# Expert answers by ScalarE, a spread blend, and GpSimd operations behind each answer scatter

**Trace summary.** How to read it: one execution, slowest core, us unless ns; L and a number is a source line. 1 busy time by engine, 2 the same in 40 slices (tenths; PEclk the granted TensorE clock), 3 DMA queues, 4 the chain that set the end, 5 groups by cost and what they waited for, 6 DMA issues and landing times. The chain is left out here.

```text
span 871.2 us, 14784 instructions
## 1 busy us (share of the span) xinstructions
PE 674.4 (77%) x4287; PEld 503.0 (58%) x4287; DVE 603.0 (69%) x1650; ACT 398.8 (46%) x989; POOL 293.4 (34%) x307
## 2 busy tenths in 40 slices
PE   4999867814889379328995978999988859999990
PEld 2999834713767258227874756565656444456660
DVE  4797578748598612286677556799894868886785
ACT  3211334715834123264434344677765534557770
POOL 1374134730000256300100000355540666746561
PEclk9999969966999779768996699899997959999995
DMA  9999901320100131319005540222211112225325
GB/s 296 220 351 188 171 19 52 86 65 0 49 1 0 10 37 24 109 43 412 3 2 101 130 134 25 59 77 76 77 38 27 46 53 69 81 60 151 86 63 148
DMA packets 91726, 79.32 MB, mean 91 GB/s; under 512 B 9617, under 2 KB 86044, under 8 KB 91136
## 3 DMA queue, kind: packets, MB, share of 16 engines
q1 hardware_dynamic: 80160, 63.88, 29.7%
q0 software_dynamic: 7072, 12.40, 5.4%
q10 hardware_dynamic: 4416, 2.10, 1.0%
HBM read 42.85 MB, written 33.78 MB: 88 GB/s over the span
## 5 line engine op out<-in xcount | busy, mean ns | idle before, releaser
L2548 DVE TENSOR_REDUCE work<-banks 128x2 f32<-128x512 f32 x128 | 83.5, 681 | 16.2 <-PE banks L2539 15.7
L3750 POOL DMA_INDIRECT ys<-work,back_to x78 | 77.9, 999 | 45.7 <-issue 21.7
L3587 PE MATMUL banks<-weights,work 128*128 x156 | 82.8, 615 | 1.3 <-issue 0.8
L2539 PE MATMUL banks<-work 96*128 96x256 bf16 x256 | 51.0, 285 | 12.4 <-DVE work L2548 7.7
L1210 POOL DMA_INDIRECT g<-rows,back_to x16 | 15.3, 957 | 125.4 <-DVE back_to L1935 113.4
L3600 PEld LDWEIGHTS banks<-consts,work 128*128 128x128 f32 x156 | 19.9, 147 | 63.7 <-DVE work L3698 31.0
L3610 PE MATMUL banks<-weights,work 128*128 x312 | 52.7, 294 | 1.2 <-DVE work L3709 1.0
L2952 PE MATMUL banks<-work 99*128 99x256 bf16 x256 | 51.7, 287 | 1.6 <-issue 1.6
L3600 PE MATMUL banks<-consts,work 128*128 128x128 f32 x156 | 33.3, 297 | 15.7 <-DVE work L3687 9.8
L3610 PEld LDWEIGHTS banks<-weights,work 128*128 128x128 f32 x312 | 43.0, 199 | 3.8 <-issue 2.1
L3067 ACT ACTIVATE tT<-banks 128x512 f32<-128x512 f32 x64 | 36.9, 597 | 14.3 <-PE banks L2952 14.1
(11 more groups left out here) (558 smaller groups left out, 1979.1 us busy)
## 6 DMA issues: line engine op xcount, KB each, us to landing
xs<-zero SPq DMA_DIRECT2D x1, 8775.0 KB, 69.0
weights<-in_w SPq DMA_DIRECT2D x1, 6668.0 KB, 19.5
weights<-in_w SPq DMA_DIRECT2D x1, 4569.5 KB, 30.3
work<-xs SPq DMA_DIRECT2D x62, 64.5 KB
weights<-in_r SPq DMA_DIRECT2D x1, 2950.5 KB, 26.1
xs<-zero SPq DMA_DIRECT2D x1, 2580.0 KB, 27.7
work<-xs SPq DMA_DIRECT2D x39, 65.0 KB
weights<-in_w SPq DMA_DIRECT2D x1, 2124.5 KB, 12.1
```

Source lines behind the costliest of these rows:

```text
L2539: ins = pe.matmul(ps[:, r * NS:(r + 1) * NS], q[0:self.ROWS, h * NS + r * 128:h * NS + r * 128 + 128], k[0:self.ROWS, h * NS:(h + 1) * NS] ...
L2548: v.tensor_reduce(self.mxb[:, 2 * h:2 * h + 2], self.n.bank(bank).rearrange("p (r n) -> p r n", r=2), AX, ALU.max, negate=True).then_inc(* ...
L3587: pe.matmul(self.mid(t), self.hT[t % 4], w1[:, bass.ds(off * 4, 512)], start=True, stop=True).then_inc(*self.prod1.up())
L3750: g.indirect_dma_start(ys[:, :], bass.IndirectOffsetOnAxis(ap=n.back_to[:, t:t + 1], axis=0), self.yb[t % self.RETURNS], None, bounds_chec ...
```

**Timings so far.**

| what | value |
|---|---|
| median of 3 runs | 870.27 us (867.99 to 875.21) |
| the profiled execution: its own time | 872.48 us |
| the profiled execution: its span | 871.2 us |
| busy, share of the span: TensorE | 674.4 us, 77% |
| VectorE | 603.0 us, 69% |
| ScalarE | 398.8 us, 46% |
| GpSimd | 293.4 us, 34% |
| mean granted TensorE clock, of full speed | 0.886 |

**Task.**

```python
# mixer of the last layer
blended  = ls1 * ((1 - alpha) * ssm_out + alpha * attn_out)
moe_out  = moe(layernorm(x + blended, ln2_g, ln2_b), Wg, W1, W2, W3)   # top 2 of 8
step_output = x + blended + ls2 * moe_out
accumulated = accumulated + weight * step_output        # 3 steps, the same rows each time
...
return accumulated + x
# feed-forward of the last layer
h = _swiglu(t @ w1 + b1)        # x_glu * sigmoid(1.702 * x_glu) * (x_lin + 1), clipped at 7
y = h @ w2 + b2
acc = acc + we[:, None] * y     # top 2 of 8
...
g = silu(x + moe(x))
x = x + s * g
```

**Change tried.**

- The feed-forward answers are made by ScalarE, `act_y`, a scaled copy out of PSUM. Their bias comes from a matmul with three bf16 rows of `answer_bias`, which GpSimd prepares once, earlier in the kernel. VectorE still makes the mixer's answers.
- The gate's early operations, 32 on VectorE, become 48 on GpSimd, one behind each answer scatter from tile 16 on.
- In the first 16 answer tiles GpSimd waits, after every fourth scatter, for the scatters to land.
- In the heads the blend and its statistics are placed in other steps; the eight rows of the first mixer group are normalised by GpSimd alone (before: six on VectorE, two on ScalarE), and the count of earlier tiles is made by two matmuls and a scan on VectorE instead of nine matmuls.

```diff
@@ class ConvWeights
+    def answer_bias(self):
+        n, g, G = self.n, self.gpsimd, self.G
+        rest, parts, ident = n.r3["mlp2_b"][0:3, :], n.answer_bias, self.c["ident"]
+        taken = (self.c["digit_sum"][0:3, 0:1], ident[0:3, 2:3])
+        g.tensor_scalar(rest, rest, LastExperts.ALPHA, None, ALU.mult).then_inc(*G.up())
+        for mask in taken:
+            ...
+            g.tensor_tensor(rest, rest, parts, ALU.subtract).then_inc(*G.up())
+        ...
+        n.answer_bias_made = G.now()
@@ class HeadsSoftmax
-            if s == 114:
+            if s == 113:
                 self.mix.pe_turn(0, 0, [h.mx.at(127)])
-            if s == 117:
+            if s == 116:
                 self.mix.pe_turn(0, 1, [self.mix.copied.at(0)])
...
-            if s >= 41 and (s - 41) % 16 in (0, 2) and s < 128:
-                self.blend.early((s - 41) // 16 * 2 + (s - 41) % 16 // 2)
-            if s in (132, 134):
-                self.blend.early((s - 108) // 2)
-            if s >= 92:
-                take(factors, 1 if s < 108 else 2)
+            if s >= 30 and (s - 30) % 16 in (0, 2):
+                self.blend.early((s - 30) // 16 * 2 + (s - 30) % 16 // 2)
+            if s >= 82:
+                take(factors)
             if s >= 120:
                 take(choose, 5)
-            if s >= 124:
+            if s >= 125:
                 take(gates, 2)
-            if s >= 126:
+            if s >= 127:
                 take(place, 3)
...
-            if s == 112:
-                self.mix.act_rows(0)
-            if s in (115, 118):
-                self.mix.act_turned(0, (s - 115) // 3)
+            if s in (114, 117):
+                self.mix.act_turned(0, (s - 114) // 3)
...
         for w in range(8):
-            some(1)
-            if w >= 2:
-                blend.rows(w - 2)
-            some(4)
+            some(3)
+            if w >= 1:
+                blend.rows(w - 1)
+            some(2)
             blend.base(w)
             if w < 6:
                 values(w + 2)
-        blend.rows(6)
+            if w == 6:
+                self.mix.pool_rows(0)
@@ class MixRoute
+    def pool_rows(self, g):
+        n, p = self.n, self.gpsimd
+        p.wait_ge(*self.factors.at(g))
+        for t in range(*self.GROUPS[g]):
+            p.tensor_scalar(n.t1[:, t, :], n.s[:, t, :], n.v[4][:, t:t + 1], n.v[5][:, t:t + 1], ALU.mult, ALU.add).then_inc(*self.rows_p.up())
...
     pe_prefix:
+        if g == 0:
+            flat = marks[:, 0:8, :].rearrange("p t e -> p (t e)")
+            pe.matmul(self.n.bank(1)[:, 0:64], self.c["before"], flat, start=True, stop=True)
+            pe.matmul(self.n.bank(1)[:, 64:128], self.c["ones"], flat, start=True, stop=True).then_inc(*self.summed.up())
+            return
@@ class LastExperts
-    FFN, TILES, RETURNS, AHEAD = 39, 78, 28, 3
+    FILLED = 16
+    FFN, TILES, RETURNS, AHEAD, SPACED = 39, 78, 28, 3, 16
...
     pe_second:
+        if self.ffn(m):
+            pe.matmul(self.y_bank(m), self.n.bf16_ones[0:3, :].bitcast(BF16)[:, 0:128], self.n.answer_bias[:, bass.ds(self.pe_off[m], 128)],
+                      start=True, stop=False)
         for f in range(2):
             ins = pe.matmul(self.y_bank(m), ...
-                            start=(f == 0), stop=(f == 1))
+                            start=(f == 0 and not self.ffn(m)), stop=(f == 1))
...
+    def act_y(self, m):
+        a = self.scalar
+        self.free_answer(a, m)
+        a.wait_ge(*self.prod2.at(m))
+        a.activation(self.yb[m % self.RETURNS], self.y_bank(m), ACT.Copy, scale=1.0 / self.ALPHA).then_inc(*self.y.up())
...
     dve_y:
-        if self.ffn(m):
-            v.scalar_tensor_tensor(out=self.yb[m % self.RETURNS], in0=self.y_bank(m), scalar=1.0 / self.ALPHA,
-                                   in1=n.r3["mlp2_b"][:, bass.ds(self.dve_off[m], 128)], op0=ALU.mult, op1=ALU.add).then_inc(*self.y.up())
...
     pool:
+        early = self.gate.early()
         for t in range(self.TILES):
...
             g.indirect_dma_start(ys[:, :], ...
+            if t < self.SPACED and t % 4 == 3:
+                g.wait_ge(*self.returned(t // 2 - 1))
+                g.wait_ge(*self.returned(t // 2))
+            if t >= self.FILLED:
+                take(early)
@@ class FfnGate
-    def early(self, t):
-        n, v = self.n, self.vector
-        v.scalar_tensor_tensor(out=n.s[:, t, :], in0=n.s[:, t, :], scalar=n.wsum[:, t:t + 1], in1=n.xn[:, t, :], op0=ALU.mult,
-                               op1=ALU.add).then_inc(*self.early_made.up())
-        if t == 0:
-            v.wait_ge(*self.sent)
-        v.tensor_scalar(n.t1[:, t, :], n.r3["ls2"], n.wsum[:, t:t + 1], None, ALU.mult).then_inc(*self.early_made.up())
+    def early(self):
+        n, p, G = self.n, self.gpsimd, self.G
+        p.wait_ge(*self.sent)
+        for t in range(NT):
+            s, t1, w = n.s[:, t, :], n.t1[:, t, :], n.wsum[:, t:t + 1]
+            p.tensor_scalar(s, s, w, None, ALU.mult).then_inc(*G.up())
+            yield
+            p.wait_ge(*G.now())
+            p.tensor_tensor(s, s, n.xn[:, t, :], ALU.add).then_inc(*self.early_made.up())
+            yield
+            p.tensor_scalar(t1, n.r3["ls2"], w, None, ALU.mult).then_inc(*self.early_made.up())
+            yield
```

More of the change, by code:

```diff
@@ L101 @@
           ("rope_cos", 256), ("rope_sin", 256), ("rot2", 128), ("rope2", 256), ("iota8", 8), ("iota320", 8),
-          ("tile_start", 40), ("scan_mask", 128), ("digits", 8), ("digit_sum", 128), ("digit_first", 8), ("row_id", 16), ("iota128", 128)]
+          ("tile_start", 40), ("scan_mask", 128), ("scan_mask8", 64), ("digits", 8), ("digit_sum", 128), ("digit_first", 8), ("row_id", 16), ("iota128", 128)]
 W0 = [("q", 128), ("k", 128), ("lepe", 384), ("qkv", 384), ("out", 128), ("router", 8), ("q_b", 1), ("k_b", 1),
@@ L204, in __init__ @@
         self.norm_factor = sb("norm_factor", [P, 4, NT])
+        self.answer_bias = sb("answer_bias", [P, 4 * C])[0:3, :].bitcast(BF16)
         self.banks = nc.alloc_psum_tensor("banks", [P, 8 * 512], F32)
@@ L2754, in pool @@
             g.tensor_tensor(n.w3[w], n.w3[w], n.r3["ls1"], ALU.mult).then_inc(*self.made.up())
+        self.answer_bias()
         yield
+    def answer_bias(self):
[4 more added lines that the diff above has]
+        for mask in taken:
+            g.wait_ge(*G.now())
+            g.tensor_copy(parts, rest).then_inc(*G.up())
+            g.wait_ge(*G.now())
+            g.tensor_scalar(parts, parts, mask, None, ALU.mult).then_inc(*G.up())
+            g.wait_ge(*G.now())
+            g.tensor_tensor(rest, rest, parts, ALU.subtract).then_inc(*G.up())
+        g.wait_ge(*G.now())
+        g.tensor_copy(parts, rest).then_inc(*G.up())
+        n.answer_bias_made = G.now()
 class Gates3(Stage):
@@ L3201, in setup @@
         self.turned, self.copied, self.sent = n.sig("turned"), n.sig("turned_out_a"), n.sig("sent_2", 16)
-        self.gated = self.top
+        self.gated, self.rows_p = self.top, n.sig("norm_gained_p")
         self.marks = [a[:, 0:9, :] for a in (n.chosen, n.tie)]
@@ L3209, in row @@
     def row(self, t):
-        return self.rows_a.at(t // 3) if t % 3 == 2 else self.rows_d.at(t - t // 3)
+        if t < 8:
+            return self.rows_p.at(t)
+        return self.rows_a.at((t - 8) // 3) if t % 3 == 2 else self.rows_d.at(t - 9 - (t - 9) // 3)
+    def pool_rows(self, g):
[3 more added lines that the diff above has]
+            p.tensor_scalar(n.t1[:, t, :], n.s[:, t, :], n.v[4][:, t:t + 1], n.v[5][:, t:t + 1], ALU.mult, ALU.add).then_inc(*self.rows_p.up())
     def sent_done(self):
@@ L3382, in dve_place_group @@
         v.wait_ge(*self.summed.at(g))
-        v.tensor_tensor(at, ps[:, 0:8, :], grow(self.bases[g], 8), ALU.add).then_inc(*D.up())
-        v.tensor_tensor(self.bases[g + 1], ps[:, 8, :], self.bases[g], ALU.add).then_inc(*D.up())
+        if g == 0:
+            tot, incl = (n.k8[i][:, T, :].rearrange("p t e -> p (t e)") for i in (5, 7))
+            v.tensor_copy(tot.rearrange("p (e t) -> p e t", t=8),
+                          n.bank(1)[:, 64:128].rearrange("p (t e) -> p e t", e=E)).then_inc(*D.up())
+            v.tensor_tensor(at, n.bank(1)[:, 0:64].rearrange("p (t e) -> p t e", e=E), grow(self.bases[0], 8), ALU.add).then_inc(*D.up())
+            v.wait_ge(*D.now())
+            v.tensor_tensor_scan(incl, self.c["scan_mask8"], tot, 0.0, ALU.mult, ALU.add).then_inc(*D.up())
+            v.wait_ge(*D.now())
+            v.tensor_tensor(tot, incl, tot, ALU.subtract).then_inc(*D.up())
+            v.tensor_tensor(self.bases[1], incl.rearrange("p (e t) -> p e t", t=8)[:, :, 7], self.bases[0], ALU.add).then_inc(*D.up())
+            v.wait_ge(*D.now())
+            v.tensor_tensor(at, at, tot.rearrange("p (e t) -> p t e", t=8), ALU.add).then_inc(*D.up())
+        else:
+            v.tensor_tensor(at, ps[:, 0:8, :], grow(self.bases[g], 8), ALU.add).then_inc(*D.up())
```

(44 more changed lines are left out.)

**Forecast.** GpSimd's scatters were taken to end last: 729 us start, 755 after 16, 829 after 48 with operations, last start 846 against about 853.7 before. So 7 us of the 9 us tile and 2 to 3 us heads gains remain: 863 us, range 855 to 871.

**Effect.** The kernel now needs 1.8% more time.

The changed kernel takes 889.11 us (median of 10 runs, 882.17 to 896.77) where the kernel before, on the same chip, takes 871.28 us (866.96 to 877.12). The ratio, taken without the two runs of the changed kernel that were over 1.5% above its fastest, is 1.0184, 95% interval 1.0148 to 1.022: about 16 us slower. Predicted were 863 us with a range of 855 to 871.

The account below looks back on a forecast made before the run.

Parts of the forecast that it names:

- GpSimd ends last: Expert loop's end: GpSimd starts its last scatter at 846 us against 844 for the answers, so 7 us are gained.
- a second path that should have gained 9 us: Feed-forward tiles, VectorE's path: 31 tiles of the loop save 0.3 us each, 9 us.
- The price of an operation behind a scatter: GpSimd, answer scatters from tile 16 on: about 0.35 us an operation, 1.55 us with its scatter, 48 times.
- its first answer: GpSimd, start of the answer scatters: expected at about 729 us, before the change 731.6 us.
- a landing wait: GpSimd, first 16 answer scatters: four waits of 1.6 us instead of the usual 0.3, ending at 755 us.
- the last scatter would start at 846 us: GpSimd, end of the expert loop: thirteen more scatters at 1.28 us after 829 us, against about 853.7 before.
- The prediction's strongest case for the other side: GpSimd: each operation costs its full 0.7 us, 48 times 0.4 us more, end about 882 us; slower by over 1% 0.07.
- Feed-forward tiles at 1.8 us: Expert loop: VectorE sets the pace at 2.1 us a tile and loses 0.284 us, giving 1.8 us a tile.
- one short bias matmul a tile: TensorE, feed-forward tiles: the change adds this matmul; the prediction gave it no price.
- The heads' gain of 2 to 3 us: Attention heads: six row operations of 0.384 us leave VectorE and TensorE's prefix shrinks, 2 to 3 us.

**Why the prediction was wrong.**

The forecast was 7 us faster; the kernel became 16 us slower. The mechanism was named, that GpSimd ends last and could eat the gain, but its terms were too small, and a second path that should have gained 9 us lost.

**The main cause: GpSimd's additional work.** In the changed kernel the gate's early operations stand on GpSimd, one behind each answer scatter. With only the gate's early operations put back on VectorE the kernel took 881.5 us, ratio to the kernel before 1.0105 instead of 1.0184, 6.9 us of the 16, and GpSimd waits for answers again as it did before the change. With only the waits for every fourth scatter to land removed, GpSimd passes from its first answer scatter to its last in 131.1 us instead of 135.3 (ratio 1.0132, not clear of the changed kernel's by itself). In the changed kernel GpSimd works from its first answer scatter at 733.1 us to its last at 868.4 with no pause over 0.35 us except the four landing waits; the end of the kernel follows 17.7 us after the start of the last scatter, 17.2 before the change.

**The price of an operation behind a scatter** is the step that failed. The prediction took 0.35 us for an operation, half of what a two-input operation on twice the columns costs, and set 1.55 us for a scatter with its operation. Measured: 1.85 us, over 48 scatters 14 us more, which alone turns the forecast of 863 us into 877. The operations took 0.67, 0.51 and 0.70 us in the mean, and the multiplications by one number per partition were dearer than the two-input sum. A single multiply-add on VectorE is two operations on GpSimd, so that there were 48 such prices and not 32; the prediction had counted them so. Two smaller terms went the same way: GpSimd reached its first answer 4 us later than forecast, and a landing wait took 2.3 us instead of 1.6, 3 us in all four. The forecast said the last scatter would start at 846 us; it started at 868.4. The prediction's strongest case for the other side, an operation at its full 0.7 us and an end at 882 us, had the right mechanism and too small a chance, 0.07 for slower by over 1%. Its own price, 1.95 us for a scatter with its operation, was higher than the 1.85 measured; it lacked the smaller terms, which is why the end came later still.

The Trainium skill's GPSIMD Engine Reference, section "Engine selection", prefers VectorE for elementwise work and calls GpSimd about twice as slow with two inputs and roughly at line rate with one. The trace agrees on the choice, but not on the second half: the one-input multiplication by `ls2` took 0.70 us on GpSimd behind a scatter and 0.29 us on VectorE in the kernel before, a ratio of 2.4. In a row of eight, without scatters between, GpSimd's one-input operations started 0.44 us apart and the like ones on VectorE before the change took 0.38 in the mean, which is nearer to line rate.

**Feed-forward tiles at 1.8 us** failed as well: they took 2.2. The prediction read VectorE, busy for 51.8 of 60 us, as the pace setter, and subtracted its answer's 0.284 us. In the same 60 us TensorE was busy for 54.6, so VectorE was not even the busier one. The stretch from the turn of tile 9 to that of tile 45, in which feed-forward tiles pass, shows what the answers were worth. With the early operations on VectorE and the bias matmul left out, ScalarE's answers passed it in 73.5 us; with the answers on VectorE it was 73.8. Nothing was gained, since VectorE then waits 8.1 us instead of 1.3 for TensorE's first product. The order of the program and these waits suggest a ring: first product, VectorE's sum and product, turn, second product, a later first product. VectorE's answer fits into the wait of that ring, and taking it away changes nothing. The bias matmul lies on TensorE, which had little idle time to give: called "one short bias matmul a tile" and given no price, it made TensorE busy for 75.8 of 78.3 us instead of 67.4 of 73.6. It cost 4.7 us over this stretch, and in time 6.8 us (ratio 1.0105 with it, 1.0027 without), once the early operations were off GpSimd.

**The heads' gain of 2 to 3 us** cannot be read off the time. With early operations and answers both back on VectorE, the ratio was 1.0043, while the kernel before with only the wider constants, the new tile and the bias preparation had 1.0073. By the two ratios the remaining change in heads and spacing gives back 2.6 us, but the intervals, 1.001 to 1.0077 and 1.0045 to 1.0101, overlap. That the constants, the tile and the preparation alone cost about 6 us (877.7 us) was not in the prediction at all, and how they do so stays open. The traces cannot say it: their stretches ahead of the loop differ with TensorE's granted clock, 0.91 up to layer 1's first gather in the one trace of the kernel before and 0.88 with these additions, and 0.92 against 0.95 in the heads.

So the 16 us divide, one step at a time: 6.9 for the early operations on GpSimd, 5.4 for ScalarE's answers with their bias matmul, and 3.7 for everything ahead of the loop and the spacing. The order of the steps matters, because GpSimd and TensorE hide each other. In the changed kernel TensorE stood still near 803 us, since the row loads of later tiles waited in SyncE's queue behind the read-back of the feed-forward answers. With that read-back issued ten steps later TensorE got 7.8 us back, and the kernel took 891.7 us, no less than with the hole (ratio 1.0224 against 1.0184).

**What to carry to other kernels.**

An engine with gaps of 0.3 us between its instructions is not idle: count its instructions, and price a moved one by the spacing of a pair where it stands, not by scaling another shape. An engine that is busy 86% of a stretch need not set its pace; look whether another is busier, look for the ring of waits, and expect a gain only from work that lies in it. Even a short instruction has a price on an engine that is busy for 91% of the stretch. When two paths end close together, a visible hole in one is worth nothing until the other is shorter, so test the hole before mending it.

**What the runs showed of the hardware.**

- GpSimd's multiplications on 128x128 took longer between scatters than in a row. The eight row operations in the heads started 0.44 us apart; the multiplications behind a scatter never took less than 0.61 us. The eight stand in another stretch, beside other work, and no run shows why they are cheaper. The line of the eight, from the changed kernel's timeline of GpSimd:

```profile
658.64 3.51 POOL L3234 TENSOR_SCALAR t<-s,small 128x128 f32<-128x128 f32 x8
```

- In the changed kernel a gap between scatter and scatter was 0.30 us, between scatter and operation 0.04 and between operation and scatter 0.17, so an operation hid only 0.1 us of itself.
- A matmul with three rows of weights and 128 columns took 0.227 us in the records and 0.13 us of each tile's time (4.7 us over 36 turns).
- The first exponential of the heads, behind the layers that the change did not touch, came 4.4 to 10.8 us later in every trace of a kernel with the wider table and the new tile than in the one trace of the kernel before. Up to layer 1's first gather the mean granted clock of TensorE was 0.88 or 0.89 in these seven and 0.91 in that one. Which of the two follows from the other, or from the new tile, no run shows.
